# Work of the split, the rotations and the row additions moved between steps of a four-layer mixer and expert kernel

## What was changed

The expert weights are laid out anew, with `Wout` first, so that `Wout` is split by the first pieces. Tables say in which step and at which place each piece is split (`HIGHS`, `POOL_LOWS`, `DVE_LOWS`), now over all eight steps. The rotations of layers 1 to 3 up to position 32 move to POOL's end of the token part. PE's order is set by step: on even steps three hidden products, the mix, then the fourth and all products back; on odd steps two hidden products ahead of the transposes of the other half. The filler products in the steps (`keep_clock`) are gone. The vector engine's first rotation no longer waits for `y2`. POOL adds the row biases in other places. In the token part, DVE takes `exp(x)` from the decay table in place of computing it from a tanh with a reciprocal.

```diff
+HIGHS = {0: (0, 0, 3), 1: (1, 1, 2), 2: (1, 1, 0), 3: (1, 1, 2), 4: (1, 1, 0), 5: (1, 1, 2), 6: (1, 1, 0), 7: (1, 1, 1)}
+POOL_LOWS = {2: (1, 2), 3: (4, 5, 6), 4: (8, 9, 10), 5: (12, 13, 14), 6: (16, 17, 18), 7: (21, 22), 8: (23,)}
+DVE_LOWS = {1: 0, 2: 3, 3: 7, 4: 11, 5: 15, 6: 19, 7: 20}
...
 # POOL, end of the token part
+            double(pool, step, rot, rotation_products, slice(EARLY_LAYERS, DEPTH), EARLY, SEQ // 8)
             row_rstd(1, slice(BATCH, BATCH + 1))
 # DVE, token part
-            issue(dve.tensor_scalar(S(OMT), S(T), -1.0, 1.0, ALU.mult, ALU.add))
-            issue(dve.reciprocal(S(Q), S(OMT)))
-            issue(dve.scalar_tensor_tensor(S(EM1), S(T), 2.0, S(Q), ALU.mult, ALU.mult))
-            issue(dve.tensor_scalar(S(E), S(EM1), 1.0, None, ALU.add))
+            issue(dve.scalar_tensor_tensor(S(EM1), E, 1.0, S(T), ALU.add, ALU.mult))
...
 # POOL, row additions
-            def row_part(t):
+            def row_scale(t):
                 pool.wait_ge(r_ve_made, t + 1)
                 pool.tensor_tensor(r_rstd[:, t:t + 1], r_ve[:], minus_half[:, 0:1], ALU.pow).then_inc(r_rstd_made, 1)
+
+            def row_bias(t):
                 if t == 0:
                     pool.wait_ge(bias_in[1], 16)
                 pool.wait_ge(row_level_made, t + 1)
                 pool.tensor_tensor(row[:, t], row[:, t], bias[:, 1], ALU.add).then_inc(h2_b_made, 1)
 
             def slot(t, p, after):
+                pool.wait_ge(low_made, made(t, 1))
+                row_bias(t)
+                if t == 0:
+                    biased_row(2)
                 if after > 0:
-                    row_part(t + 1)
+                    row_scale(t + 1)
+                if t == 0:
+                    biased_row(TILES - 1)
...
             pool.wait_ge(z_lo_made, 2)
-            biased_row(TILES - 1)
-            row_part(0)
+            for n in POOL_LOWS[UNITS]:
+                split_low(n)
+            biased_row(1)
+            row_scale(0)
             row_rstd(0, UNITS + 1)
...
 # DVE, in a step
-                if i >= 2:
-                    split_low((i - 1) * GROUP - 1)
+                if not first_leads(i):
+                    split_low(DVE_LOWS[i])
...
-                if two is not None:
-                    dve.wait_ge(y2_made, two + 1)
                 dve.tensor_tensor(turned_y, ...)
...
+                if i > 0 and first_leads(i):
+                    split_low(DVE_LOWS[i])
 # DVE, behind the steps
-            row_low(0, 0)
+            row_low(0, 0, [0])
+            row_level(1)
+            row_low(0, 0, [1])
+            residual(1)
             normalize(0, UNITS + 1)
-            row_level(1)
-            residual(1)
...
 # PE, slot
-                base(t, p, [2])
+                early = 3 if t > 0 else 4
+                base(t, p, range(2, early))
                 turn_low(t)
-                base(t, p, [3, 4, 5])
+                base(t, p, range(early, 6))
 # PE, in a step
-                if i >= 2:
-                    keep_clock(4 if i == 2 else 8, 7)
+                if 1 <= i <= 2:
+                    center_weights(2 + i)
                 if first_leads(i):
                     turn_normal(0, one)
+                    state_before_mix(one)
+                    if two is not None:
+                        turn_normal(1, two)
+                        state_before_back(two)
+                        hidden(two, range(3))
+                else:
+                    turn_normal(1, two)
+                    state_before_back(two)
+                    hidden(two, range(2))
+                    turn_normal(0, one)
+                    hidden(two, range(2, FC))
+                    back(two)
+                    state_before_mix(one)
...
                 center_mix(one)
-                if two is not None and before < FC:
-                    back(two, range(before, FC))
+                if two is not None and first_leads(i):
+                    hidden(two, range(3, FC))
+                    back(two)
```

More of the change, by code:

```diff
@@ L69 @@
 HALVES = VOC // HALF
-WF_BASE, WF_AG = 0, KC * VOC
-WF_OUT = WF_AG + KC * AG
-WF_B = WF_OUT + VOC
+WF_OUT, WF_BASE = 0, VOC
+WF_AG = WF_BASE + KC * VOC
+WF_B = WF_AG + KC * AG
 N_WF = WF_B + VOC
@@ L200, in tokens_and_projection @@
         g2 = sb(ctx, "g2", [P, TOK, BATCH])
-        small = sb(ctx, "small", [P, 20, TOK])
+        small = sb(ctx, "small", [P, 18, TOK])
         half = sb(ctx, "half", [P, DEPTH])
@@ L258, in tokens_and_projection @@
         mag_made = sem(ctx, "mag_made")
+        grown = sem(ctx, "grown")
         trig_made = sem(ctx, "trig_made")
@@ L289, in tokens_and_projection @@
         CONSTS = 8
+        ONE = NA + NB1 + 1
+        assert POWERS[ONE] == 1
         TURN_STEPS = 2
@@ L367, in tables @@
                 if q == 0:
-                    pool.wait_ge(mag_made, NJ)
+                    pool.wait_ge(grown, 1)
+                    pool.wait_ge(mag_made, NJ - 1)
                 else:
@@ L461, in _ @@
             S = lambda k: small[:, k]
-            X, THETA, K, R, RHO, DT, EAR, T, OMT, EM1, E, S2, ER_, EI, PAR2, AR2, A2, Q, AR, TA = range(20)
+            X, THETA, K, R, RHO, DT, EAR, T, EM1, S2, TA, ER_, EI, PAR2, AR2, A2, Q, AR = range(18)
+            E = mag[:, :, ONE]
             p_im, c_ab = par[:, 1], par[:, 2:4]
@@ L493, in _ @@
             dve.wait_ge(act_small, 3)
-            issue(dve.tensor_scalar(S(OMT), S(T), -1.0, 1.0, ALU.mult, ALU.add))
+            dve.wait_ge(grown, 1)
+            issue(dve.scalar_tensor_tensor(S(EM1), E, 1.0, S(T), ALU.add, ALU.mult))
             dve.wait_ge(turns_steps, 1)
             dve.tensor_scalar(whole_turns, turns[:], ROUND, None, ALU.add).then_inc(rounded, 1)
-            settle(0)
-            issue(dve.reciprocal(S(Q), S(OMT)))
+            dve.tensor_scalar(center[:], ident[:], -1.0 / DIM, None, ALU.add).then_inc(center_made, 1)
             part_of_turn(0)
-            settle(0)
-            issue(dve.scalar_tensor_tensor(S(EM1), S(T), 2.0, S(Q), ALU.mult, ALU.mult))
-            dve.tensor_scalar(center[:], ident[:], -1.0 / DIM, None, ALU.add).then_inc(center_made, 1)
-            settle(0)
-            issue(dve.tensor_scalar(S(E), S(EM1), 1.0, None, ALU.add))
             issue(dve.reciprocal(S(Q), S(A2)))
@@ L525, in _ @@
             issue(dve.tensor_tensor(hs_ps[:, 1], first_ps[:, 1], both[:, 0], ALU.add))
-            dve.wait_ge(act_small, 5)
-            mul(TA, S(S2), S(S2))
-            mul(EI, S(EI), S(E))
+            dve.wait_ge(act_small, 6)
+            mul(EI, S(EI), E)
+            mul(TA, S(TA), E)
             settle(1)
-            mul(TA, S(TA), S(E))
-            settle(0)
             issue(dve.tensor_tensor(both[:], wider(S(EI)), hs_ps, ALU.mult))
+            settle(1)
             issue(dve.scalar_tensor_tensor(S(ER_), S(TA), -2.0, S(EM1), ALU.mult, ALU.add))
@@ L543, in tables @@
                 if q == 0:
-                    dve.wait_ge(mag_made, NJ)
+                    dve.wait_ge(mag_made, NJ - 1)
                     dve.wait_ge(g_made, 2)
@@ L617, in _ @@
         def _(act):
-            X, THETA, K, R, RHO, DT, EAR, T, OMT, EM1, E, S2, ER_, EI = range(14)
+            X, THETA, K, R, RHO, DT, EAR, T, EM1, S2, TA, ER_, EI = range(13)
             act.wait_ge(consts, CONSTS)
@@ L625, in _ @@
             act.activation(small[:, T], small[:, X], ACT.Tanh, scale=0.5).then_inc(act_small, 1)
+            act.activation(mag[:, :, ONE], small[:, X], ACT.Exp).then_inc(grown, 1)
             for j, steps in enumerate(POWERS):
-                if steps > 0:
+                if steps > 0 and j != ONE:
                     act.activation(mag[:, :, j], small[:, X], ACT.Exp, scale=float(steps)).then_inc(mag_made, 1)
@@ L683, in _ @@
             act.wait_ge(dve_small, R_CLAMPED)
+            act.activation(small[:, S2], small[:, R], ACT.Sin, scale=0.5).then_inc(act_small, 1)
             act.activation(small[:, EI], small[:, R], ACT.Sin).then_inc(act_small, 1)
-            act.activation(small[:, S2], small[:, R], ACT.Sin, scale=0.5).then_inc(act_small, 1)
+            act.wait_ge(act_small, 4)
+            act.activation(small[:, TA], small[:, S2], ACT.Square).then_inc(act_small, 1)
             sines(0)
@@ L692, in _ @@
                 act.activation(xT[:, k // 2, 4 * (k % 2):4 * (k % 2) + 4], text_bank[k], ACT.Copy).then_inc(xT_moved, 1)
+            round_turns(1)
             move_bin()
-            round_turns(1)
             group = 0
@@ L809, in layers_and_experts @@
         UNITS = DEPTH * BATCH
-        PIECES = LOADS * SPLITS
-        GROUP = 4
-        assert PIECES == GROUP * (UNITS - 2)
+        assert LOADS == UNITS
         squares = [buf(f"squares{n}", [P, CH, P]) for n in (1, 2)]
@@ L875, in layers_and_experts @@
         late_rows_ps = [banks[:, b] for b in (6, 7)]
-        weights_ps = [banks[:, 6 + k % 2].rearrange("p (c d) -> p c d", d=DIM) for k in range(1 + DEPTH)]
```

(133 more changed lines are left out.)

4 lines of the change are left out of this document (1 added, 3 removed).

## The program it belongs to

```python
h = s4d_kernel(log_dt, x, B, inv_A_real, A_imag, 1024)      # (16, 128, 1024): 128 token rows from 64 complex states
h = concatenate([h, txt], axis=1)                           # (16, 256, 1024)
# attn: Win to width 128, then four layers, then Wout
def body(h, p):                                             # h: (b, 256, 128)
    y = silu(layernorm(h)); y = sconv(y, phazor, last_conv) # a complex decay along the 256 positions
    h = h + y * scl
    y = silu(layernorm(h) @ w1.T + b1) @ w2.T + b2          # 128 -> 512 -> 128
    return h + y
h = h + (layernorm(layers(layernorm(h) @ Win.T + bin)) @ Wout.T + bout)
# ffn: base product 1024 x 1024 plus top-2 of 8 low-rank experts of rank 16
n = layernorm(h)
h = h + n @ base_w.T + base_b + 2 * sum_e weight_e * (n @ lora_A[e].T @ lora_B[e].T)
```

## The kernel as it stood

| what | value |
|---|---|
| time, median of 3 | 229.6 us (229.57 to 229.8) |
| the profiled execution | 228.87 us, span of its slowest core 227.1 us |
| spans of the 8 cores | 224.6 to 227.1 us |
| mean granted clock of PE, slowest core | 0.955 |
| busy: PE / DVE / ACT / POOL | 187.6 / 139.1 / 122.2 / 128.4 us |

### One profiled run, no edit

How to read it: one execution, slowest core, us unless ns; L and a number is a source line. 1 busy time by engine, 2 the same in 40 slices (tenths; PEclk the granted TensorE clock), 3 DMA queues, 4 the chain that set the end, 5 groups by cost and what they waited for, 6 DMA issues and landing times. The chain is left out here.

```text
span 227.1 us, 3603 instructions; the slowest of 8 cores (224.6 to 227.1 us)
## 1 busy us (share of the span) xinstructions
PE 187.6 (83%) x1186; PEld 165.5 (73%) x1186; DVE 139.1 (61%) x322; ACT 122.2 (54%) x307; POOL 128.4 (57%) x211
## 2 busy tenths in 40 slices
PE   0055299989978869999999999927889999999994
PEld 0055199979977758799799788826778888888882
DVE  0999999898957724755856774716324634634402
ACT  3999477979553687879778787640203003003000
POOL 3858879999953457899999987441004004004000
PEclk9999569999999997999999999995999999999999
DMA  4895000000002860434270000000001101101102
GB/s 83 161 314 201 1 1 3 0 0 3 0 0 40 227 211 4 129 83 157 113 248 7 3 1 0 3 1 0 0 0 49 47 0 45 51 0 42 50 0 92
DMA packets 4385, 13.45 MB, mean 59 GB/s; under 512 B 912, under 2 KB 1296, under 8 KB 4112
## 3 DMA queue, kind: packets, MB, share of 16 engines
q1 hardware_dynamic: 4368, 13.24, 19.5%
HBM read 11.14 MB, written 2.10 MB: 58 GB/s over the span
## 5 line engine op out<-in xcount | busy, mean ns | idle before, releaser
L1575 PE MATMUL banks<-wf,x_hi 128*128 128x512 f32 x128 | 37.5, 410 | 0.0
L737 PE MATMUL k_ps<-xs,ys 128*128 128x128 f32 (+1 forms) x256 | 32.1, 287 | 5.1 <-POOL ys L382 4.3
L737 PEld LDWEIGHTS k_ps<-xs,ys 128*128 128x128 f32 x256 | 31.4, 204 | 5.9 <-issue 5.8
L1575 PEld LDWEIGHTS banks<-wf,x_hi 128*128 128x128 f32 x128 | 24.3, 196 | 5.5
L1045 POOL TENSOR_TENSOR row<-row,kT 128x1024 f32<-128x1024 f32 x4 | 9.5, 2385 | 26.9 <-ACT row L1405 26.9
L1575 PE MATMUL banks<-wf,x_lo 128*128 128x512 f32 x64 | 21.2, 403 | 0.0
L1535 PE MATMUL banks<-y2l,w 128*128 128x256 f32 x64 | 17.3, 418 | 0.7 <-ACT y2l L1353 0.4
L382 POOL TENSOR_TENSOR ys<-w_im,n 128x512 f32<-128x512 f32 x16 | 17.2, 1080 | 0.5
L1030 POOL TENSOR_TENSOR wf<-wf_raw,wf 128x472 fp32r<-128x472 f32 x14 | 17.2, 1253 | 0.5 <-POOL rot L108 0.5
L1362 ACT ACTIVATE s<-banks,b_sb 128x256 f32<-128x256 f32 x32 | 14.3, 474 | 5.6 <-PE banks L1535 5.5
L1025 POOL TENSOR_TENSOR l_rstd<-var,minus_half 128x2 f32<-128x2 f32 x18 | 12.6, 704 | 7.6 <-ACT squares L1331 7.6
(11 more groups left out here) (222 smaller groups left out, 460.4 us busy)
## 6 DMA issues: line engine op xcount, KB each, us to landing
wf_raw<-in_experts SPq DMA_DIRECT2D x6, 708.0 KB, 5.4
out<-row SPq DMA_DIRECT2D x8, 256.0 KB, 2.0
w_raw<-in_experts SPq DMA_DIRECT2D x2, 708.0 KB, 4.9
row<-in_txt SPq DMA_DIRECT2D x2, 512.0 KB, 8.0
w<-in_w_t SPq DMA_DIRECT2D x1, 1024.0 KB, 10.9
w_raw<-in_w_n SPq DMA_DIRECT2D x1, 1024.0 KB, 12.7
kT<-in_row_bias SPq DMA_DIRECT2D x2, 512.0 KB, 7.4
win_sb<-in_win_n SPq DMA_DIRECT2D x1, 512.0 KB, 5.3
```

What stands on the lines that cost most here:

```text
L737: mm = pe.matmul(to, y[:, r, part, h:h + 2].rearrange("p h b c -> p (h b c)"), x[:, r, h:h + heads].rearrange("p h b a -> p (h b a)"), sta ...
L1575: mm = pe.matmul(dst[:, half(h)], x, w, start=(start and k == 0), stop=(stop and k == 2))
```

## Timing with the edit

The edit saved 4.8% of the run time.

The kernel after the change takes 219.0 us (median of 4, 218.26 to 219.1) against 229.7 us (229.57 to 230.42) for the kernel before in the same session: ratio 0.952, 95% interval 0.949 to 0.955, 10.7 us less. The profiled execution took 218.26 us with a span of 216.3 us. Predicted were 217.6 us, 213.5 to 221.5.

What follows compares the result with a forecast made beforehand. It took PE's waits behind the steps, a latency chain of about 7.75 us a step, and POOL in the token part as bounds. 229.6 - 8.6 - 3.6 = 217.4 us, stated as 217.6 for small new waits, range 213.5 to 221.5.

Steps and rivals of the forecast that it cites:

- 5.2 us of idle, 2.2 us of half clock, 1.2 us for the gate, 8.6 us in all: Behind the eight steps: PE's idle before the second Wout product, half speed after it, and the low-rank gate's wait return 8.6 us.
- the term for the clock: Behind the steps: PE ran 4.4 us at half speed right after the gap; about 2.2 us lost there should return.
- 3.9 us from the even steps: Three even steps: 0.7 us from the first rotation ahead of a split, 0.6 us from the mix ahead of products back.
- 0.9 us from the odd steps, 1.2 us given back to ACT's sums: Three odd steps gain some 0.3 us each without fillers; ACT's sums ending steps 3 and 5 cost about 1.2 us.
- The token part held by POOL, a gain of 0.3 us that POOL's rotations use up again: Token part: POOL sets its time, so it gains perhaps 0.3 us, which POOL's rotations in step 0 use up.
- The failed step: Token part: POOL was taken to hold it, leaving a gain of perhaps 0.3 us.
- POOL's rotations priced at 0.3 us: Step 0: POOL's rotations there use up the token part's gain of perhaps 0.3 us.
- The strongest rival, 233 us if the steps need the fillers: Steps: without fillers six steps run slower, adding 12 us; only 8.6 us gained, 233 us; chance of slower 0.05.
- The forecast's price of 2 us for a fall: Steps: one without fillers, at the lower clock, takes 2 us longer, as step 1 did; six add 12 us.

## Looking back

### Why the prediction was right, and where its steps missed

The main cause of the outcome is the stretch behind the steps. Before, PE stood there 5.23 us for DVE, which had queued the level of row tile 1 behind a norm that waited for POOL's 2.34 us row addition:

```profile
153.15 0.71 POOL L1025 TENSOR_TENSOR l_rstd<-var,minus_half 128x2 f32<-128x2 f32 x1
153.90 0.42 DVE L1110 TENSOR_TENSOR xn<-banks,l_rstd 128x256 f32<-128x256 f32 x1 [4.19 <-POOL l_rstd L1025]
154.24 0.21 DVE L1212 SCALAR_TENSOR_TENSOR level<-banks,sums,mv 128x1 f32<-128x1 f32 x1
```

The granted clock then read 0.5 while PE ran from 154.5 to about 159 us; and PE stood 1.39 us more for the expert gate. With these three edits alone (DVE's order, POOL's addition in the tile's slot, one more base chunk ahead of the low-rank transpose) the kernel took 220.3 us against 229.7, ratio 0.960, 9.3 us of the change's 10.7.

- **5.2 us of idle, 2.2 us of half clock, 1.2 us for the gate, 8.6 us in all: right.** In the traces the stretch went from 88.6 to 80.0 us. What the forecast did not see is that the terms are not separate. DVE's order alone took 5.1 us off and POOL's addition alone 3.7, because each leaves a gap, of 2.6 us and of 1.8 us. Behind the first the clock fell to 0.5 on all eight cores, behind the second on three of eight, where the stretch took 1.5 us longer than on the others, and the slowest core sets the time. So the term for the clock was earned in full only with both gaps gone.
- **3.9 us from the even steps: the mechanism was there, the term was mis-sized.** The first rotation no longer stands behind a 1.30 us split, and the mix ends 6.88 us into step 6 (127.80 less 120.92) where it ended 8.29 us into it. But the steps hold two chains, one for each batch entry, and only one got shorter. The end of the mix of step 6 before, and the variance right behind it:

```profile
130.07 0.61 PE L1505 MATMUL banks<-center_sc,conv_im 128*128 128x128 f32 x4
...
130.72 0.37 ACT L1331 ACTIVATE squares<-banks,eps_part 128x128 f32<-128x128 f32 x1 [0.28 <-PE banks L1505]
```

and the timeline of after at the end of step 6:

```profile
126.66 1.26 POOL L1053 TENSOR_TENSOR row<-row,kT 128x512 f32<-128x512 f32 x1
126.83 1.59 DVE L1145 TENSOR_TENSOR wf<-wf_raw,wf 128x472 fp32r<-128x472 f32 x1
...
127.19 0.61 PE L1552 MATMUL banks<-center_sc,conv_im 128*128 128x128 f32 x4
...
128.07 1.95 PE L1596 MATMUL banks<-w2c,s 128*128 128x128 f32 x16
128.27 0.47 ACT L1399 ACTIVATE s<-banks,b_sb 128x256 f32<-128x256 f32 x1 [1.13 <-PE banks L1584]
128.64 0.36 ACT L1363 ACTIVATE squares<-banks,eps_part 128x128 f32<-128x128 f32 x1
...
130.06 0.37 ACT L1363 ACTIVATE squares<-banks,eps_part 128x128 f32<-128x128 f32 x1 [0.61 <-PE banks L1596]
```

The mix is done at 127.80, but ACT first serves the fourth SiLU (128.27, having waited 1.13 us for PE) and starts the variance at 128.64, 0.84 us late. The other chain is in front anyway: the products back, now behind the mix, end at 130.02, 9.1 us into the step where it was 9.2, and the next variance starts right behind them, at 130.06. Steps 2, 4 and 6 gained 1.8 us, not 3.9. With the fourth SiLU moved behind the next variance and ACT's sums cut to 8 columns, steps 2 to 7 took another 1.5 us less, of 4.6 that a count of ACT's delays alone would promise.
- **0.9 us from the odd steps, 1.2 us given back to ACT's sums: a net loss of 0.3 forecast, 0.7 measured.** The timeline of after at the end of step 5:

```profile
118.04 1.95 PE L1596 MATMUL banks<-w2c,s 128*128 128x128 f32 x16
...
119.88 1.07 ACT L1436 ACTIVATE x_hi<-wf 128x1024 fp32r<-128x1024 f32 x1
...
120.92 0.38 ACT L1363 ACTIVATE squares<-banks,eps_part 128x128 f32<-128x128 f32 x1
```

The products back end at 119.99, and the variance waits for the sum until 120.92. Steps 3 and 5 took 8.15 us, where 7.76 was before.
- **The token part held by POOL, a gain of 0.3 us that POOL's rotations use up again: wrong.** Alone, its change (the exponential taken from the decay table, without the reciprocal) took 2.0 us off (ratio 0.991, 0.988 to 0.995), and in the traces the steps start 1.3 us sooner on the slowest core and 2.2 by the medians of the eight. The failed step took POOL, busy nearly throughout that part, for the engine that sets its pace; POOL stood 1.8 us for the sines of later chunks, which stood for the phases from DVE. The waits of before in 22 to 71 us (waited for: us in total, times, longest):

```profile
POOL w_im L372 <- ACT sin L643: 1.8, 2, 1.5
```

and those of after:

```profile
POOL w_im L376 <- ACT sin L644: 0.3, 1, 0.3
```

DVE, without the reciprocal and with one multiplication less ahead of `g`, starts the phases of chunk 1 at 23.26 instead of 24.50 us on the slowest core; that is the 1.3 us. On the others they start at 22.6 to 23.2 instead of 24.4 to 25.1.
- **Steps 0 and 1: POOL's rotations priced at 0.3 us, step 1 longer by 0.8.** Step 0 is 0.7 us shorter on the slowest core, where ACT had waited 1.40 us for the row bias ahead of its last variances; on six of the eight cores it takes 8.8 us before and after. Step 1 is longer everywhere: at full clock 8.29 us instead of 7.5, and the clock fell in it on five cores instead of one. The timeline of after:

```profile
80.37 0.46 POOL L108 TENSOR_TENSOR rot<-rotation_products 128x128 f32<-128x128 f32 x1
...
81.00 1.38 POOL L1040 TENSOR_TENSOR l_rstd<-var,minus_half 128x2 f32<-128x2 f32 x2 [0.18 <-POOL rot L108]
...
83.41 2.05 PE L1584 MATMUL banks<-y2l,w 128*128 128x256 f32 x4 [0.31 <-ACT y2l L1390]
```

Step 0's rotations keep POOL until 80.83, so the roots come late (81.00; the variance was made at about 79.9), and on this core four hidden records take 2.05 us at the lower clock (1.10 on a core at full clock). That the roots come late and the clock falls more often are seen together; no run moved the rotations back to show that one makes the other.
- **The strongest rival, 233 us if the steps need the fillers: not met, yet not empty.** In the old order, taking the fillers out alone cost 1.4 us (ratio 1.006, 1.0025 to 1.009): on some cores the clock fell to 0.5 behind a stretch in which PE was busy 1.34 of 3 us. The forecast's price of 2 us for a fall was a little high: step 1, which has no fillers, took 9.05 us before on the one core where the clock fell and 7.5 on the seven where it did not, and step 4 without fillers took 10.33 us with the fall and 8.66 without it, so 1.5 to 1.7 us. In the new order the granted clock reads 1.00 on all eight cores in every 8 us window from 90 to 154 us, which holds steps 2 to 7, without fillers. The Trainium skill's page "TensorE: Matmul & The Clock Gate", in its part on HAM oscillation, says that idle time between stretches of work lets the array fall back and every stretch then starts cold; the traces agree on six of eight cores, with hidden products at 3.68 us behind an idle stretch of 1.79 us against some 2 us elsewhere, and on two the clock stayed at 1.00 behind the same stretch. By that rule the mix and the products back, which now fill the time of the variance, are what replaced the fillers; no run here took the new order and put gaps back to show it.

The gain was 10.7 us against 12.0 forecast, since two misses cancel in part: on the slowest core 2.7 us too much from the steps, 1.3 us too little from the token part. That they have opposite signs is luck, and it brought the time closer than the steps of the sum were. Measured alone, the stretch behind the steps (9.3) and the token part (2.0) already add up to 11.3 us, so by this sum the rearranged steps bring nothing clear of noise to the time; no run had them alone. In the traces steps 2 to 7 are 1.1 us shorter, and step 1 gives that back, 0.8 us of it at full clock and more where the clock falls. The stretch behind the steps is 80.0 us where it is 79.3 with its three edits alone. Why those 0.7 us come back was not tried.

### What to carry to other kernels

Where two units of work alternate on the same engines, follow both chains for a whole period before putting a price on an earlier operation: what is moved ahead in one chain can stand in the way of the other. A gap of PE that comes from the order of another engine's queue can be worth more than its idle time, because the clock may fall behind it; if another gap of some 2 us is left close by, part of that is lost again on some cores, so judge such edits together, not one by one. Read a step on all eight cores before you explain it from the slowest: a clock that fell there by chance, or a late transfer, looks like a property of the kernel. An engine that is busy all through a stretch need not set its pace: read what it itself waits for.

### What the runs showed of the hardware that was not expected

- The clock can fall behind a gap of less than 2 us, and need not. Behind 5.23 us of idle PE (the kernel before) and behind 2.6 us (DVE's order alone changed) it fell to 0.5 on all eight cores. Behind 1.82 us (POOL's addition alone moved) it fell on three of eight, behind 1.79 us in step 4 (the fillers alone taken out) on six of eight, and behind 1.39 us at the gate on none.
- The split of one 472-column piece on DVE took 0.64 us in step 4 of after (start 110.96), with POOL idle, 1.30 us in step 5 (116.14) beside POOL's own splits, and 1.59 us in step 6 (126.83) beside its row addition. The Trainium skill's "GPSIMD Engine Reference", in the table on SBUF interfaces, says that POOL shares them with VectorE, with contention when a DVE instruction has two SBUF inputs; the trace agrees, with a factor of 2 and more.
